# Operator products on row halves with adjacent copies, folds on VectorE alone, expansion by octets, last tap groups channel by channel

## The chip, the cores and the metric

The kernel runs on one core of a Trainium2 chip. Its time is device microseconds (us) of one execution. A core has TensorE (PE, matmuls into PSUM; the profile shows weight loads as PEld), VectorE (DVE), ScalarE (ACT), GpSimd (POOL) and SyncE (SP), which here only issues DMAs. Each engine takes its own program in order; the kernel writes every semaphore wait by hand. A float32 matmul of the program appears in the trace as two instructions, each with a weight load of its own.

## What is computed

A batch of 8 images of 64 channels and 32 x 32 pixels goes through two layers. The first filters the centred spectrum of each image with a 7 x 7 kernel made from that image's own spectrum, the second is a large depthwise convolution with a normalised, gated residual. Cut to what matters:

```python
xf = fftshift(fft2(x, norm='ortho'))                      # layer 0
mag = abs(xf).mean(axis=1)
center = mag[:, h0:h0 + 7, w0:w0 + 7].reshape(B, 49)
params = relu(center @ w1 + b1) @ w2 + b2
kern = _aniso_kernels(params)                             # (B, 7, 7), sums to 1
filt = conv(stacked real and imaginary parts, kern, pad 3)
rr, ii = einsum('bchw,oc->bohw', filt halves, wr)
x = ifft2(ifftshift(rr + i ii), norm='ortho').real + x

y = depthwise_conv(x, dw_w, 17 x 17, pad 8)               # layer 1
y = einsum('oc,nchw->nohw', pw_w, y)
y = gamma * (y - mean) * rsqrt(var + eps) + beta          # over channels and pixels
y = gelu(y); s = mean(y over pixels)
g = sigmoid(silu(s @ fc1.T + fc1_b) @ fc2.T + fc2_b)
out = x + y * g
```

## The kernel before

No Fourier transform of the whole image is made. The filter in the spectrum is, in the pixel domain, one operator per image: a product with a row operator for each image row (block diagonal in groups of four rows, `ops2` in `arena`, 128 x 128 per image and row group) and a correction of low rank that comes from the zero padding (the `hop` operators, 7 x 7 pairs for 16 columns at a time). The work goes through these stages.

Parameters. TensorE takes 49 spectrum values per channel (L666), ScalarE squares them and takes roots (L344, L346), VectorE sums over channels into `center` (L454). Two small layers (L678, ReLU L350, L683) give three parameters per image, added at L459; a chain of small VectorE operations (L463 to L494) gives the exponent, ScalarE `kern` (L361). TensorE sums `kern` (L689) and mixes it into operator coefficients with 18 products (L692), VectorE scales them into `coef` twice (L502): for even columns in partitions 0 to 51 and for odd ones in 64 to 115, in separate column halves, so that the rest of `coef` must be zero.

Projection. The input image and its vertically turned copy (`xr`, by DMA) are added into `even` by VectorE (`fold`, L448) and subtracted into `odd` by GpSimd (L330). `project` (L642) multiplies them with constants into two PSUM banks, which ScalarE copies into `zq` (L374). `keep_warm` (L652) is matmuls of zeros with no other use.

Build. For each of 8 groups of four image columns (`BUILD`) TensorE makes two products of 116 rows and 288 columns (L703) in a pair of banks; three pairs take turns (`pair_banks`), so the product of group i waits for the copies of group i - 3. `evacuate` copies a pair: the correction's part into `hop` (L284, four copies), then the row operators into the diagonal blocks of `ops2` (L290, four copies of 32 partitions and 256 elements). Even groups are copied by VectorE, odd ones by ScalarE; `zq` is ScalarE's too, behind its second group.

The h product (L716), 32 small matmuls of `hop` with `zq`, gives `h`, copied to SBUF at L377 and L510. Then TensorE goes over 4 pairs of images, called maps here: `filtered(b)` (16 matmuls at L731, then the expansion of `h` at L740 into the same banks), and `mixed(b)` (L754), the 1 x 1 mixing, one or two maps behind. VectorE and ScalarE copy `u`, VectorE adds the residual into `x1` (`add_mixed`, L517).

Convolution. 16 steps of two channels (of 32 per half), each 9 shifts of four 64 x 64 matmuls at L785 with Toeplitz weights (`taps`), in 8 groups of 4 channels, 1.15 MB each. SP loads group 4 early, groups 0 to 3 when the last build product is done (they take the place of its constants), group 5 after the h product, groups 6 and 7 (in the room of `ops2`) after all four filtered maps. Then come pointwise products (L794), normalisation, GELU, gates and the output (L618), with nothing in them that the change touches.

Of the kernel before, what the change touches and what calls it, by code (L numbers as in the profile page):

```python
# [8 lines left out]
ALU = mybir.AluOpType  # L9
# [35 lines left out]
HM = Q * XH  # L45
GF = GY // 2
# [4 lines left out]
def constants():  # L51
# [56 lines left out]
    expand = np.zeros((Q, XH, 2, N // 2, XH))  # L108
# [10 lines left out]
    for k in range(2):  # L119
# [4 lines left out]
        "project": project.reshape(P, -1), "expand": expand.reshape(HM, -1),  # L124
# [5 lines left out]
def build(nc, x, x_turned, x_rows, weights, consts, out):  # L130
    ctx = ExitStack()
    with ctx:
# [16 lines left out]
        hop = arena[:, 8192:8192 + 4 * B * HM].rearrange("p (q b m n) -> p q b m n", q=2, b=B, m=2)  # L149
        opc_rows = toep1[:, 0:2048].rearrange("p (x n) -> p x n", x=XH)  # L150
        opc = opc_rows[0:OPK]
# [23 lines left out]
        coef = sb("coef", [OPK, 2, GRP, B])  # L175
        expand = sb("expand", [HM, 2, N // 2, XH])
# [55 lines left out]
        u_psum, u_act, u_dve = sem("u_psum"), sem("u_act"), sem("u_dve")  # L232
# [38 lines left out]

        def pair_banks(i):
            return (6, 0, 4)[i % 3]

        def evacuate(copy, i, pairs_done, rows_done):

            col, bank = BUILD[i], pair_banks(i)
            src = ps[:, bank:bank + 2, 0:2 * GRP * B].rearrange("p k (x g) -> p k x g", x=2)
            o = GY * B
            for qh in range(2):  # L280
                for k in range(2):
                    x = col + 2 * k
                    dst = hop[:, qh, :, x // XH, 0:QP[qh] * XH].rearrange("p b (e x) -> p x e b", x=XH)
                    last = copy(dst[:, x % XH:x % XH + 2], src[:, k, :, o:o + QP[qh] * B].rearrange("p x (e b) -> p x e b", b=B))  # L284
                o += QP[qh] * B
            last.then_inc(pairs_done, 1)
            diag = arena[:, 0:8192].rearrange("p (g n) -> p n g", n=P)
# [49 lines left out]
        def _(act):  # L337
# [20 lines left out]
            act.wait_ge(coef_zero, 2)  # L358
# [18 lines left out]
            nc.scalar.copy(h[0:HM, 0, :], ps[0:HM, 2, :]).then_inc(h_act, 1)  # L377
# [53 lines left out]
        def _(dve):  # L431
# [10 lines left out]
            nc.vector.memset(coef[:], 0.0).then_inc(coef_zero, 1)  # L442
# [7 lines left out]
            fold(0)  # L450
            fold(1)
# [3 lines left out]
            fold(2)  # L455
            fold(3)
# [42 lines left out]
            dve.wait_ge(coef_zero, 2)  # L499
            dve.wait_ge(coef_psum, 1)  # L500
            for k in range(2):
                tt(coef[64 * k:64 * k + JY * COEF, k], ps[0:JY * COEF, 5, 0:GRP * B].rearrange("p (g b) -> p g b", b=B),  # L502
                   norm[:].unsqueeze(1).to_broadcast([JY * COEF, GRP, B]), ALU.mult).then_inc(coef_ready, 1)
# [6 lines left out]
            nc.vector.tensor_copy(h[0:HM, 1, :], ps[0:HM, 3, :]).then_inc(h_dve, 1)  # L510
# [120 lines left out]
        def _(pe):  # L631
            mm = nc.tensor.matmul
            STEPS = 2 * GF * 2

            def project(first, end):


                for step in range(first, end):
                    qh, g, par = step // (2 * GF), step // 2 % GF, step % 2
                    if qh == 0:  # L640
                        pe.wait_ge(even_ready if par else odd_ready, g + 1)
                    last = mm(ps[64 * par:64 * par + 64, 2 + qh, :], proj[:, g, qh, 64 * par:64 * par + 64],  # L642
                              (even if par else odd)[:, g, :], start=g == 0, stop=g == GF - 1)
                if end == STEPS:
# [28 lines left out]
            keep_warm(4)  # L673
# [12 lines left out]
            project(0, STEPS - 4)  # L686
# [8 lines left out]
            project(STEPS - 4, STEPS - 2)  # L695
# [3 lines left out]
            for i, col in enumerate(BUILD):  # L699
                if i >= 3:  # L700
                    pe.wait_ge(built_act if (i - 3) % 2 else built_dve, (i - 3) // 2 + 1)
                for k in range(2):
# [207 lines left out]
```

## Time and profile before

| | us |
|---|---|
| median of 3 timed runs | 131.65 (130.24 to 133.29) |
| the profiled execution | 129.57 |
| its span in the trace | 127.7 |
| PE, PEld busy | 105.1, 79.1 |
| DVE, ACT, POOL busy | 59.0, 39.9, 16.0 |
| mean granted share of TensorE's clock | 0.922 |

The profile shows one execution, which is somewhat shorter than the median of the timed ones. Times inside it count from the start of its span. A row of the timeline names start, length, engine, line, operation, and the output and input tiles; "x4" is the number of instructions in the row. The chain of waits is the work that ended last, followed back from the end; "issue" is time in which the engine waited for nothing that the profile shows. TensorE's clock is granted in full (2.4 GHz) or by half (1.2 GHz).

### The profile page before, as it was taken

How to read it: one execution, taken by the hardware profiler on the slowest of the kernel's cores; microseconds unless marked ns; L12 is line 12 of the kernel's file. 1: busy time of each engine (PE TensorE's matmuls, PEld its weight loads, DVE VectorE, ACT ScalarE, POOL GpSimd, SP SyncE). 2: the span in 40 equal slices, each digit the busy share in tenths (PEclk: the TensorE clock that was granted, in tenths of full speed). 3: DMA queues.
4: the chain of work that ended last, by engine and by line, in shares of the span. 5: the costliest groups of instructions: out<-in, count | busy, mean ns of one | idle time of the engine just before them, and what ended most of it. 6: DMA issues, size and time to landing. Idle time of an engine off the chain costs nothing.

```text
span 127.7 us, 4286 instructions
## 1 busy us (share of the span) xinstructions
PE 105.1 (82%) x1958; PEld 79.1 (62%) x1958; DVE 59.0 (46%) x147; ACT 39.9 (31%) x104; POOL 16.0 (13%) x12
## 2 busy tenths in 40 slices
PE   7999299999789999999998688889899898725410
PEld 7635152464449978879788677889888742304410
DVE  1001997539996201605279960000000487755872
ACT  3102005517899401101100003030030227887810
POOL 8940990000000000000000000000000000112000
PEclk9999955999999999999999999999999999995555
DMA  3999999900004999900099000000000000000475
GB/s 116 369 392 406 457 416 345 357 20 3 0 3 173 410 438 416 404 17 5 0 343 392 14 5 0 5 5 5 5 5 5 5 0 0 0 0 0 172 292 193
DMA packets 5233, 19.77 MB, mean 155 GB/s; under 512 B 720, under 2 KB 1264, under 8 KB 3936
## 3 DMA queue, kind: packets, MB, share of 16 engines
q1 hardware_dynamic: 4880, 19.36, 38.8%
q8 instruction: 15, 0.25, 0.8%
q10 hardware_dynamic: 336, 0.16, 0.5%
q14 instruction: 2, 0.02, 0.0%
HBM read 17.41 MB, written 2.10 MB: 153 GB/s over the span
## 4 chain that ended last, share of the span: by engine, by line
PE 62%; DVE 15%; issue 9%; DMA 6%; SPq 3%; ACT 1%; POOL 1%; POOLq 1%; DVEq 1%; ACTq 0%
PE ps L785 23%; PE ps L642 7%; PE ps L754 6%; PE ps L740 6%; DMA nat<-x_turned 6%; PE ps L731 6%; DVE arena L290 5%; PE ps L716 4%; PE ps L794 4%; SPq L298 3%; DVE nat L618 2%; PE ps L703 2%; DVE arena L284 2%; DVE xadd L549 2%; PE ps L816 1%
## 5 line engine op out<-in xcount | busy, mean ns | idle before, releaser
L785 PE MATMUL ps<-x,toep 64*64 64x112 f32 (+4 forms) x720 | 18.4, 255 | 3.7 <-issue 3.3
L785 PEld LDWEIGHTS ps<-x,toep 64*64 64x64 f32 x720 | 17.3, 132 | 4.8 <-issue 4.3
L335 POOL TENSOR_TENSOR gn<-gn,half 128x5 f32<-128x5 f32 (+1 forms) x2 | 2.0, 1012 | 95.5 <-DVE gn L578 95.5
L785 PE MATMUL ps<-x,arena 64*64 64x112 f32 (+4 forms) x432 | 11.3, 256 | 1.1 <-issue 1.1
L385 ACT COPY x<-ps 128x512 f32<-128x512 f32 x6 | 3.2, 589 | 27.4 <-PE ps L785 27.4
L785 PEld LDWEIGHTS ps<-x,arena 64*64 64x64 f32 x432 | 10.4, 132 | 1.9 <-issue 1.9
L542 DVE COPY x<-ps 128x384 f32<-128x384 f32 x1 | 0.6, 558 | 23.7 <-PE ps L785 23.7
L448 DVE TENSOR_TENSOR x<-x,nat 128x512 f32<-128x512 f32 x4 | 5.5, 1402 | 11.2 <-DMA nat<-x_turned 11.2
L703 PE MATMUL ps<-coef,toep 116*128 116x288 f32 x32 | 9.1, 421 | 1.6 <-DVE arena L290 1.6
L642 PE MATMUL ps<-x,toep 128*64 128x512 f32 x16 | 10.1, 775 | 0.0
L642 PE MATMUL ps<-nat,toep 128*64 128x512 f32 x16 | 10.0, 775 | 0.0
L290 ACT COPY arena<-ps 32x256 f32<-32x256 f32 x16 | 9.5, 597 | 0.1
L290 DVE COPY arena<-ps 32x256 f32<-32x256 f32 x16 | 9.4, 587 | 0.2
L703 PEld LDWEIGHTS ps<-coef,toep 116*128 116x128 f32 x32 | 5.7, 189 | 5.8 <-DVE arena L290 3.4
L794 PE MATMUL ps<-xadd,tail 128*128 128x512 f32 x16 | 7.9, 618 | 1.5 <-DVE xadd L549 1.2
L525 DVE COPY nat<-ps 128x512 f32<-128x512 f32 x4 | 2.8, 692 | 12.1 <-PE ps L740 12.1
L754 PEld LDWEIGHTS ps<-tail,nat 128*64 128x64 f32 x256 | 7.7, 138 | 1.0 <-issue 1.0
L754 PE MATMUL ps<-tail,nat 128*64 128x64 f32 x256 | 8.1, 223 | 0.0
L740 PE MATMUL ps<-expand,front 112*128 112x256 f32 x32 | 8.0, 392 | 0.0
L731 PE MATMUL ps<-arena,x 128*64 128x128 f32 x128 | 7.8, 274 | 0.0
L652 PE MATMUL ps<-const-float32-0.0 64*64 64x128 f32 x144 | 7.2, 363 | 0.8 <-PEq L894 0.8
L539 DVE STREAM_TRANSPOSE x1t<-x 128x512 f32<-128x512 f32 x8 | 7.8, 1047 | 0.0
(121 smaller groups left out, 142.8 us busy)
## 6 DMA issues: line engine op xcount, KB each, us to landing
toep<-w_toep SPq DMA_DIRECT2D x5, 1152.0 KB, 11.2
arena<-w_toep SPq DMA_DIRECT2D x3, 1152.0 KB, 9.0
x<-x_pix SPq DMA_DIRECT2D x8, 256.0 KB, 4.7
xadd<-x_rows SPq DMA_DIRECT2D x1, 2048.0 KB, 16.1
out<-nat SPq DMA_DIRECT2D x8, 256.0 KB, 2.0
nat<-x_turned SPq DMA_DIRECT2D x2, 512.0 KB, 7.8
toep<-c_ops SPq DMA_DIRECT2D x1, 1024.0 KB, 10.9
toep<-c_project SPq DMA_DIRECT2D x1, 512.0 KB, 8.8
```

The costliest lines, as they stand in the source:

```text
L290: last = copy(diag[rows, N * r + col:N * r + col + IXG, :].rearrange("p (k x) g -> p k x g", k=2), src[rows, :, :, 0:GY * B])
L448: tt(even[:, k, :], x0[:, k, :], xr[:, k, :], ALU.add).then_inc(even_ready, 1)
L539: nc.vector.transpose(x1t[:, b, :, :], x1v[:, :, b, :].rearrange("p c g -> p g c")).then_inc(x1t_ready, 1)
L642: last = mm(ps[64 * par:64 * par + 64, 2 + qh, :], proj[:, g, qh, 64 * par:64 * par + 64], (even if par else odd)[:, g, :], start=g == 0, ...
L652: mm(ps[64 * j:64 * j + 64, 6 + r, 0:P], zeros[64 * r:64 * r + 64, 0:64], zeros[64 * r:64 * r + 64, :], start=True, stop=True)
L703: last = mm(ps[:, pair_banks(i) + k, 0:2 * GRP * B], opc[:, col // 2 + k, :], coef[:].rearrange("p k g b -> p (k g b)"), start=True, stop= ...
L716: last = mm(ps[0:n, 2 + m, C * b:C * b + C], hop[:, qh, b, m, 0:n], zq[:, qh, C * b:C * b + C], start=qh == 0 and b == 0, stop=qh == 1, sk ...
L731: mm(ps[C * bh:C * bh + C, NAT[b] + k, P * (g % 4):P * (g % 4) + P], x0[:, g, P * b + C * bh:P * b + C * bh + C], ops2[:, g, 2 * b + bh, : ...
L740: last = mm(o[:, :, 16 * m:16 * m + 16], h[0:HM, m, P * b:P * b + P], expand[:, k, :, :].rearrange("p y x -> p (y x)"), start=False, stop= ...
L754: last = mm(ps[64 * f:64 * f + 64, MIXED[b] + g // 8, 64 * (g % 8):64 * (g % 8) + 64], u[:, b, 64 * g:64 * g + 64], wrv[:, f, :, :], start ...
L785: last = mm(o.rearrange("p (b g) -> p b g", b=B)[:, :, g0:g1], taps(2 * t + j)[rows, 64 * (DELTA - d):64 * (DELTA - d) + 64], x1v[rows, 2 ...
L794: mm(ps[:, Y_BANK[b], :], pw, dwt[:, b, :, :].rearrange("p g x -> p (g x)"), start=True, stop=True).then_inc(y_psum, 1)
```

## The change

The coefficients `coef` lose their zero halves: each row half (partitions 0 to 51 and 64 to 115) now holds one copy of 144 columns, and a build step is four matmuls, two per row half, instead of two of 116 rows. A bank holds the two columns of one parity, so four neighbouring image columns are read from two banks and written next to each other. `evacuate` makes two `hop` copies instead of four and still four row copies; their innermost four elements are neighbours in SBUF and lie in two banks in PSUM. ScalarE copies groups 0, 1, 3, 5 and 7, VectorE 2, 4 and 6, and VectorE copies `zq`, behind group 4.

`hop` is laid out by octets of columns, with one octet from column 0 and one from column 64, so that its weights are 120 and 88 columns wide instead of 112 and 48. `h` then has its two octets in the two row halves, and the expansion of a map is 8 matmuls of 56 rows and 128 columns, in two turns of four: in the first each row half writes one bank, then PE waits for its own semaphore `turned`, and in the second they write the other bank.

Both folds are VectorE's, none GpSimd's: the sum over channels goes ahead of all of them; one pair of folds follows it, one fold stands behind the exponent and five behind `coef`. `project(0)` runs behind the parameter products, `project(1)` to `project(3)` behind build products 2, 3 and 4. `keep_warm` grows from 4 to 6 ahead of `center`, and a `keep_warm(10)` stands behind `project(0)`. Tap groups 6 and 7 are loaded a channel at a time, each behind one of the first eight steps of the convolution. The core of the diff:

```diff
@@ constants, layout
+XO = XH // 2
+HOP_COLS = [64 + Q * XO, 64 + R * XO]
-    expand = np.zeros((Q, XH, 2, N // 2, XH))
+    expand = np.zeros((2, 64, N, XO))
...
-            expand[p, x, :, :, x] = -E[:, p].reshape(2, N // 2)
+            expand[x // XO, XO * p + x % XO, :, x % XO] = -E[:, p]
-        coef = sb("coef", [OPK, 2, GRP, B])
-        expand = sb("expand", [HM, 2, N // 2, XH])
+        coef = sb("coef", [OPK, GRP, B])
+        expand = sb("expand", [P, N, XO])
@@ evacuate
+        ON_DVE = [2, 4, 6]
-            src = ps[:, bank:bank + 2, 0:2 * GRP * B].rearrange("p k (x g) -> p k x g", x=2)
+            src = ps[:, bank:bank + 2, 0:2 * GRP * B].rearrange("p k (i g) -> p g i k", i=2)
             for qh in range(2):
-                for k in range(2):
-                    x = col + 2 * k
-                    dst = hop[:, qh, :, x // XH, 0:QP[qh] * XH].rearrange("p b (e x) -> p x e b", x=XH)
-                    last = copy(dst[:, x % XH:x % XH + 2], src[:, k, :, o:o + QP[qh] * B].rearrange("p x (e b) -> p x e b", b=B))
+                octet = 64 * (col % XH // XO)
+                dst = hop[qh][:, :, col // XH, octet:octet + QP[qh] * XO].rearrange("p b (e x) -> p e b x", x=XO)
+                last = copy(dst[:, :, :, col % XO:col % XO + IXG].rearrange("p e b (i k) -> p e b i k", k=2),
+                            src[:, o:o + QP[qh] * B].rearrange("p (e b) i k -> p e b i k", b=B))
...
-                last = copy(diag[rows, N * r + col:N * r + col + IXG, :].rearrange("p (k x) g -> p k x g", k=2),
-                            src[rows, :, :, 0:GY * B])
+                last = copy(diag[rows, :, N * r + col:N * r + col + IXG].rearrange("p g (i k) -> p g i k", k=2),
+                            src[rows, 0:GY * B])
@@ SP
-            sp.wait_ge(u_psum, B4)
-            for g in range(6, 8):
-                sp.dma_start(tap_rooms[g], dram[g]).then_inc(t_in[g], 16)
+            for c in range(2 * TGROUP):
+                g, k = 6 + c // TGROUP, c % TGROUP
+                sp.wait_ge(ch_done, c + 1)
+                sp.dma_start(tap_rooms[g][:, k, :], dram[g][:, k, :]).then_inc(t_in[g], 16)
@@ POOL
-            nc.gpsimd.memset(arena[:, 0:8192], 0.0).then_inc(ops_zero, 1)
-
-            for g in range(GF):
-                pool.wait_ge(x_in[g], 16)
-                pool.wait_ge(in_xr[g // 2], 16)
-                nc.gpsimd.tensor_tensor(odd[:, g, :], x0[:, g, :], xr[:, g, :], ALU.subtract).then_inc(odd_ready, 1)
+            nc.gpsimd.memset(arena[:, 0:HOP1], 0.0).then_inc(ops_zero, 1)
+
@@ ACT
             for i in range(len(BUILD)):
-                if i % 2:
+                if i not in ON_DVE:
                     act.wait_ge(built, i + 1)
                     evacuate(nc.scalar.copy, i, pairs_act, built_act)
-                if i == 3:
-
-                    act.wait_ge(zq_psum, 1)
-                    for qh in range(2):
-                        last = nc.scalar.copy(zq[:, qh, :], ps[:, 2 + qh, :])
-                    last.then_inc(zq_ready, 1)
@@ DVE
-            nc.vector.memset(coef[:], 0.0).then_inc(coef_zero, 1)
...
+            def fold_odd(k):
+                dve.wait_ge(x_in[k], 16)
+                dve.wait_ge(in_xr[k // 2], 16)
+                tt(odd[:, k, :], x0[:, k, :], xr[:, k, :], ALU.subtract).then_inc(odd_ready, 1)
...
-            fold(0)
-            fold(1)
             dve.wait_ge(mag_ready, 1)
...
-            fold(2)
-            fold(3)
+            fold(0)
+            fold_odd(0)
...
             tt(g(19), g(14), g(15), ALU.add).then_inc(expo_ready, 1)
+            fold(1)
             dve.wait_ge(ksum_psum, 1)
...
+            fold_odd(1)
+            for k in range(2, GF):
+                fold(k)
+                fold_odd(k)
             dve.wait_ge(ops_zero, 1)
-            for i in range(len(BUILD)):
-                if i % 2 == 0:
-                    dve.wait_ge(built, i + 1)
-                    evacuate(nc.vector.tensor_copy, i, pairs_dve, built_dve)
+            for i in ON_DVE:
+                dve.wait_ge(built, i + 1)
+                evacuate(nc.vector.tensor_copy, i, pairs_dve, built_dve)
+                if i == 4:
+                    dve.wait_ge(zq_psum, 1)
+                    for qh in range(2):
+                        last = nc.vector.tensor_copy(zq[:, qh, :], ps[:, 2 + qh, :])
+                    last.then_inc(zq_ready, 1)
@@ PE
-            keep_warm(4)
+            keep_warm(6)
...
-            project(0, STEPS - 4)
+            project(0)
+            keep_warm(10)
...
-                for k in range(2):
-                    last = mm(ps[:, pair_banks(i) + k, 0:2 * GRP * B], opc[:, col // 2 + k, :],
-                              coef[:].rearrange("p k g b -> p (k g b)"), start=True, stop=True)
+                for step in range(2):
+                    for k in range(2):
+                        rows = slice(64 * k, 64 * k + JY * COEF)
+                        last = mm(ps[:, pair_banks(i) + k, GRP * B * step:GRP * B * step + GRP * B], opc_rows[rows, col // 2 + step, :],
+                                  coef[rows, :, :].rearrange("p g b -> p (g b)"), start=True, stop=True)
                 last.then_inc(built, 1)
-                if i == 2:
-                    project(STEPS - 2, STEPS)
+                if 2 <= i <= 4:
+                    project(i - 1)
...
-                for k in range(2):
-                    o = ps[:, NAT[b] + k, :].rearrange("p (y x) -> p y x", x=N)
-                    for m in range(2):
-                        last = mm(o[:, :, 16 * m:16 * m + 16], h[0:HM, m, P * b:P * b + P],
-                                  expand[:, k, :, :].rearrange("p y x -> p (y x)"), start=False, stop=m == 1,
-                                  skip_group_check=True)
-                last.then_inc(u_psum, 1)
+                expanded(b, 0)
+
+            def expanded(b, turn):
+
+                for m in range(2):
+                    for k in range(2):
+                        o = (k + turn) % 2
+                        x = XH * m + XO * o
+                        out_map = ps[:, NAT[b] + k, :].rearrange("p (y x) -> p y x", x=N)[:, :, x:x + XO]
+                        last = mm(out_map, h[64 * o:64 * o + Q * XO, m, P * b:P * b + P],
+                                  expand[64 * o:64 * o + Q * XO, N // 2 * k:N // 2 * k + N // 2, :].rearrange("p y x -> p (y x)"),
+                                  start=False, stop=turn == 1, skip_group_check=True)
+                last.then_inc(u_psum if turn else turned, 1)
+
+            def finished(b):
+
+                pe.wait_ge(turned, b + 1)
+                expanded(b, 1)
```

`finished(b)` is called right behind each `filtered(b)`.

## Rows read from the trace of the kernel before

**Rows 1.** The page: clock granted in 40 slices, and one DMA issue

```profile
PEclk9999955999999999999999999999999999995555
...
toep<-c_project SPq DMA_DIRECT2D x1, 512.0 KB, 8.8
```

**Rows 2.** The chain that ended last, in order of time: start, length, what

```profile
4.95 7.36 DMA nat<-x_turned
...
14.70 0.42 DVE center L454
...
38.73 5.24 PE ps L716 x63
...
45.78 1.92 PE ps L740 x8
...
69.93 1.48 issue
71.41 3.24 PE ps L785 x128
74.65 0.48 issue
```

**Rows 3.** Stretches: length, busy (instructions) by engine, clock, DMA share, GB/s

```profile
14.00:15.00 1.00, 0.00 (x0) 0.00 (x0) 1.00 (x2) 0.00 (x0) 1.00 (x2) 1.00 1.07 449
...
16.00:17.00 1.00, 1.00 (x9) 0.91 (x6) 1.00 (x2) 0.00 (x0) 1.00 (x1) 0.50 1.06 451
```

**Rows 4.** The timeline from 11 to 28 us: start, length, engine, line

```profile
11.72 1.11 PE L652 MATMUL ps<-const-float32-0.0 64*64 64x128 f32 x32
11.83 0.38 ACT L346 ACTIVATE front<-ps 128x256 f32<-128x256 f32 x1 [0.85 <-PE ps L672]
...
12.46 6.79 POOL L330 TENSOR_TENSOR nat<-x,nat 128x512 f32<-128x512 f32 x4 [4.76 <-DMA nat<-x_turned]
...
16.09 1.21 PEld L683 LDWEIGHTS ps<-hid,net 32*113 32x113 f32 x6 [0.33 <-ACT hid L350]
...
18.04 0.17 DVE L459 TENSOR_TENSOR par<-ps,net 113x24 f32<-113x24 f32 x1
...
18.25 1.03 DVE L463 SCALAR_TENSOR_TENSOR geo<-par 113x16 f32<-113x16 f32 x1
...
23.81 0.17 DVE L494 TENSOR_TENSOR geo<-geo 113x8 f32<-113x8 f32 x1
...
25.13 0.90 PEld L692 LDWEIGHTS ps<-kern,toep 113*52 113x52 f32 x17
...
26.32 0.63 DVE L502 TENSOR_TENSOR coef<-ps,norm 52x144 f32<-52x144 f32 x2 [0.59 <-PE ps L692]
...
27.07 2.72 PEld L703 LDWEIGHTS ps<-coef,toep 116*128 116x128 f32 x12 [0.87 <-issue]
```

**Rows 5.** Line L448, the folds of VectorE: ns min/median/max, first and last start

```profile
L448 DVE TENSOR_TENSOR x<-x,nat x4: 691/1584/1750, 12.4 to 16.4; 128x512 f32<-128x512 f32 x4
```

**Rows 6.** The timeline at the first evacuation, VectorE

```profile
28.41 0.71 DVE L284 COPY arena<-ps 128x112 f32<-128x112 f32 x4 [1.46 <-PE ps L703]
29.02 2.39 DVE L290 COPY arena<-ps 32x256 f32<-32x256 f32 x4
```

**Rows 7.** Groups by line and shape: busy us, mean ns, idle before and releaser

```profile
L731 PE MATMUL ps<-arena,x 128*64 128x128 f32 x128 | 7.8, 274 | 0.0
...
L385 ACT COPY x<-ps 128x512 f32<-128x512 f32 x6 | 3.2, 589 | 27.4 <-PE ps L785 27.4
...
L525 DVE COPY nat<-ps 128x512 f32<-128x512 f32 x4 | 2.8, 692 | 12.1 <-PE ps L740 12.1
...
L542 DVE COPY x<-ps 128x384 f32<-128x384 f32 x1 | 0.6, 558 | 23.7 <-PE ps L785 23.7
```

**Rows 8.** The timeline in the h product, TensorE

```profile
38.57 0.81 PE L716 MATMUL ps<-zq,arena 128*112 128x64 f32 x7
...
40.29 1.24 PE L716 MATMUL ps<-zq,arena 128*48 128x64 f32 x16
```

More of the change, by code:

```diff
@@ L123, in constants @@
         "dft": dft.reshape(P, -1), "early": early, "mix": mix2.reshape(P, -1), "ops": ops2.reshape(P, -1),
-        "project": project.reshape(P, -1), "expand": expand.reshape(HM, -1),
+        "project": project.reshape(P, -1), "expand": expand.reshape(P, -1),
         "gmean": np.full((P, P), 1 / P),
@@ L148, in build @@
         ops2 = arena[:, 0:8192].rearrange("p (g b n) -> p g b n", g=GY, b=B)
-        hop = arena[:, 8192:8192 + 4 * B * HM].rearrange("p (q b m n) -> p q b m n", q=2, b=B, m=2)
+        HOP0 = 8192 + 2 * B * HOP_COLS[0]
+        HOP1 = HOP0 + 2 * B * HOP_COLS[1]
+        hop = [arena[:, 8192:HOP0].rearrange("p (b m n) -> p b m n", b=B, m=2),
+               arena[:, HOP0:HOP1].rearrange("p (b m n) -> p b m n", b=B, m=2)]
         opc_rows = toep1[:, 0:2048].rearrange("p (x n) -> p x n", x=XH)
-        opc = opc_rows[0:OPK]
         proj = toep1[:, 2048:3072].rearrange("p (g q n) -> p g q n", g=GF, q=2)
@@ L231, in build @@
         h_psum, h_act, h_dve = sem("h_psum"), sem("h_act"), sem("h_dve")
-        u_psum, u_act, u_dve = sem("u_psum"), sem("u_act"), sem("u_dve")
+        turned, u_psum, u_act, u_dve = sem("turned"), sem("u_psum"), sem("u_act"), sem("u_dve")
         x1_psum, x1_ready = sem("x1_psum"), sem("x1_ready")
@@ L270, in build @@
         HIDDEN_BANK, GATE_BANKS = 0, [1, 2]
+        ON_DVE = [2, 4, 6]
+        BY_DVE = [sum(j in ON_DVE for j in range(i + 1)) for i in range(len(BUILD))]
+        BY_ACT = [sum(j not in ON_DVE for j in range(i + 1)) for i in range(len(BUILD))]
         def pair_banks(i):
@@ L366, in _ @@
             for i in range(len(BUILD)):
-                if i % 2:
+                if i not in ON_DVE:
                     act.wait_ge(built, i + 1)
                     evacuate(nc.scalar.copy, i, pairs_act, built_act)
-                if i == 3:
-                    act.wait_ge(zq_psum, 1)
-                    for qh in range(2):
-                        last = nc.scalar.copy(zq[:, qh, :], ps[:, 2 + qh, :])
-                    last.then_inc(zq_ready, 1)
             act.wait_ge(h_psum, 1)
-            nc.scalar.copy(h[0:HM, 0, :], ps[0:HM, 2, :]).then_inc(h_act, 1)
+            nc.scalar.copy(h[0:HOP_COLS[0], 0, :], ps[0:HOP_COLS[0], 2, :]).then_inc(h_act, 1)
             for b in range(B4):
@@ L632, in _, with project @@
             mm = nc.tensor.matmul
[L633 to L644, printed above, removed]
+            def project(g):
+                for qh in range(2):
+                    for par in range(2):
+                        if qh == 0:
+                            pe.wait_ge(even_ready if par else odd_ready, g + 1)
+                        last = mm(ps[64 * par:64 * par + 64, 2 + qh, :], proj[:, g, qh, 64 * par:64 * par + 64],
+                                  (even if par else odd)[:, g, :], start=g == 0, stop=g == GF - 1)
+                if g == GF - 1:
                     last.then_inc(zq_psum, 1)
@@ L700, in _ @@
                 if i >= 3:
-                    pe.wait_ge(built_act if (i - 3) % 2 else built_dve, (i - 3) // 2 + 1)
-                for k in range(2):
-                    last = mm(ps[:, pair_banks(i) + k, 0:2 * GRP * B], opc[:, col // 2 + k, :],
-                              coef[:].rearrange("p k g b -> p (k g b)"), start=True, stop=True)
+                    if i - 3 in ON_DVE:
+                        pe.wait_ge(built_dve, BY_DVE[i - 3])
+                    else:
+                        pe.wait_ge(built_act, BY_ACT[i - 3])
+                for step in range(2):
[3 more added lines that the diff above has]
+                                  coef[rows, :, :].rearrange("p g b -> p (g b)"), start=True, stop=True)
                 last.then_inc(built, 1)
-                if i == 2:
-                    project(STEPS - 2, STEPS)
+                if 2 <= i <= 4:
+                    project(i - 1)
             pe.wait_ge(zq_ready, 1)
             for m in range(2):
-                pe.wait_ge(pairs_act, len(BUILD) // 4 * (m + 1))
-                pe.wait_ge(pairs_dve, len(BUILD) // 4 * (m + 1))
+                pe.wait_ge(pairs_act, BY_ACT[len(BUILD) // 2 * (m + 1) - 1])
+                pe.wait_ge(pairs_dve, BY_DVE[len(BUILD) // 2 * (m + 1) - 1])
                 for qh in range(2):
-                    n = QP[qh] * XH
+                    n = HOP_COLS[qh]
                     for b in range(B):
-                        last = mm(ps[0:n, 2 + m, C * b:C * b + C], hop[:, qh, b, m, 0:n], zq[:, qh, C * b:C * b + C],
+                        last = mm(ps[0:n, 2 + m, C * b:C * b + C], hop[qh][:, b, m, 0:n], zq[:, qh, C * b:C * b + C],
                                   start=qh == 0 and b == 0, stop=qh == 1, skip_group_check=True)
@@ L719, in _ @@
             pe.wait_ge(in_tail, 16 * len(TAIL))
[L720 to L721 removed]
+            pe.wait_ge(built_act, BY_ACT[-1])
+            pe.wait_ge(built_dve, BY_DVE[-1])
             def filtered(b):
@@ L759, in _ @@
             filtered(0)
+            finished(0)
             filtered(1)
+            finished(1)
             mixed(0)
             filtered(2)
+            finished(2)
             mixed(1)
             filtered(3)
+            finished(3)
             mixed(2)
@@ L774, in _ @@
                 if 2 * t % TGROUP == 0:
-                    pe.wait_ge(t_in[2 * t // TGROUP], 16)
+                    group = 2 * t // TGROUP
+                    pe.wait_ge(t_in[group], 16 if group < 6 else 16 * TGROUP)
                 if t == STEPS_T - 1:
```

12 lines of the change are left out of this document (4 added, 8 removed).

## The prediction

> **What bounds the kernel now.** I read the page first, for the engines and slices. TensorE (PE) is full nearly everywhere, and its clock row shows two half-speed stretches, slices 5 and 6 and the last four [rows 1]. Then I read the chain that ended last, in order of time: it says which work sets the end in each stage [rows 2]. Five stages matter. (a) To 27.1 us, the parameter network: the chain waits for the turned image (7.36 us of DMA), then VectorE (DVE) folds it before it reduces `center` at 14.70. The products of L703 start at 27.07 [rows 2, 4]. (b) 28.4 to 38.7, the build: three banks pass between the products and two copying engines, and the chain is DVE copy after copy [rows 2, 6]. (c) 38.7 to 44.0, the h product. (d) To 67, four maps in turn: filtered, expansion (1.92 us each), mixed. (e) The depthwise convolution, with a stop after each 128 matmuls: 0.48 us as a rule, 1.48 us once, at 69.93 [rows 2]. Behind 101 us nothing is changed.
>
> **Stage a, parameters.** `mag` is ready at 11.83 + 0.38 = 12.21 [rows 4]. DVE spent the time to 14.70 in folds that shared with GpSimd (POOL): alone a fold takes 0.69, beside POOL's (12.46 to 19.25) up to 1.75 [rows 4, 5]. Now `center` comes first: 12.28 to 12.69. PE is not free then: `keep_warm(6)` is 48 instructions where 32 took 1.11 with their tail, 0.11 for four [rows 4], so it is issued by about 13.1. From there the hidden product, its ReLU and `keep_warm(2)` go as before, and the six parameter products run at full clock (113 columns of weights at 0.1 each; at half clock they took 0.19). They end at about 14.8. The add of L459 stood at 18.04 because a fold was ahead of it; now the two folds that are ahead (0.6 each) end at 14.0, so it starts at 14.85. L463 took 1.03 beside POOL's last fold; its equals take 0.17, a further 0.86 [rows 4]. The exponent that ended at 23.98 ends at 19.9, and `kern` is written at 20.4. Meanwhile PE waits for the projection constants (SP issues them behind the two turned halves, from 4.95 at some 0.5 each, so at 6.0, and they land 8.8 later: about 15 [rows 1, 2]), does `project(0)` (4 slots of 512 columns, at L703's 0.23 for 288 some 0.42 each) and `keep_warm(10)` (20 groups of four, 0.11 each), and is free at 19.2: the weight sum no longer waits behind 512-column products. Eighteen mixing products take 1.0, the two coefficient products of DVE 0.63 [rows 4]: `coef` is ready at 22.5, products at 22.6 instead of 27.07. One fold (0.6) lies before the sum of `kern`, in a wait. POOL's larger memset (6.9 x 11520/8192 = 9.7 us) ends by 10.6 and holds nobody. The dropped memset of `coef` (0.3, at 0.9 us) was hidden.
>
> **Stage b, copies.** Neighbours in a row cost 1.05 ns an element on DVE ((692 - 558)/128 from L525 and L542) over a fixed 0.15, and less on ScalarE (ACT), whose L385 moves 512 in 589 ns. Scattered columns cost 1.75: L290 takes 0.60 for 256 [rows 6, 7]. So a row copy of 256 goes from 0.60 to about 0.43 (DVE) and 0.38 (ACT), and the hop copies from four in 0.61 to two of 224 and 96 elements in 0.33. One evacuation: 3.02 before; 0.33 + 4 x 0.43 = 2.06 on DVE, 1.85 on ACT after (ACT's pace before is taken as the same 3.0). The lower bound is this, the upper is 2.9, if adjacency does nothing. I take the lower: L385 and L542 have the same form, four or three neighbours written from strided PSUM. The Trainium skill (SBUF — State Buffer, on its cachelines) says four float32 in one 16-byte line are free, but also that any PSUM pattern that isn't contiguous slows matmuls down. The new source steps between two banks at each element, so the page's second half speaks against this edit. The trace has no such slowing at a stride of 128 [rows 7]; by the first half the stage is as I sum it, by the second it is the last rival.
>
> **Stage b, products.** A product is now four of 144 columns on 52-row halves, eight instructions in four pairs. If both halves run at once, a pair takes 0.12 and a product 0.49 (before 0.97). In the convolution 64 x 64 quarters run at 25 ns an instruction, 0.10 for four [rows 2]; one alone with its some 110 columns would need about that, so four positions do run together. Whether a full 128-column weight load of one half also overlaps the other's isn't shown: bounds 0.12 and 0.23 a pair. I take 0.12. Now the order, with PE in program order. Products 0, 1, 2: 22.6 to 24.1; ACT starts on product 0 at 23.45 and ends it at 25.3, and product 1 at 27.15. PE puts `project(1)` (1.75) behind product 2, `project(2)` behind 3, `project(3)` behind 4: product 3 at 26.0, product 4 at 28.4, product 5 only at 30.9. So ACT, done with 3 at 29.0, idles to 31.75, takes 5 to 33.6 and 7 to 35.45. DVE, held by five folds after `coef` (5 x 0.6), starts product 2 at 25.6, ends 27.7; product 4 at 29.25 to 31.3; zq behind it to 32.6; then 6. The h product therefore starts at 32.7 instead of 38.7, set by PE's projections and zq, no longer by copies. If copies gained nothing the same walk gives 34.4, 1.7 later.
>
> **Stage c.** Weight columns set its pace: sixteen instructions of 112 columns took 1.72 (38.57 to 40.29), about 0.105 each behind the first, and the 48-column ones 0.056, so 0.77 ns a column [rows 2, 8]. With 120 and 88 columns: 0.111 and 0.087, 32 of each, 6.3 us instead of 5.24. `filtered(0)` starts at about 39.1 instead of 44.0 (38.73 + 5.24): **-4.9 us** for a to c. All evacuations are done by then.
>
> **Stage d.** Before, 8 instructions of 256 columns in 1.92 a map. After, 16 of 128 columns, in pairs: by 0.77 ns a weight column 0.117 a pair, 0.94 in all. New is the wait on `turned`: PE waits for its own last matmul, with the second turn and all later work behind it, and ACT's and DVE's u copies wait for that. No row shows it; bounds: nothing, and a 128-column product's whole length from start to end (0.27, L731 [rows 7]) and the 0.12 from the end of `coef` to the next weights [rows 4], together 0.4. I take 0.3. The Trainium skill (TensorEngine Tiling (Array Packing), Key Properties) says a change of tiling mode drains PE. The shape already changes twice a map and its cost, about 0.2, lies in the 1.92 (eight at L703's pace, 0.23 x 256/288, are 1.64 [rows 4]); that number of changes stays. Sum 1.44 a map, four maps: **-1.9 us** (bounds -3.1 and, if halves take turns, +1.9).
>
> **Stage e.** The 1.48 stop fell while 2.4 MB of taps (groups 6 and 7) were arriving; the later ones are 0.48. Each stop ends 128 matmuls: I read it as an instruction fetch, late behind these taps. Now those taps come as 8 transfers of 0.29 MB, one after each of the first eight steps, the last at mid-stage and needed four or more steps later. That takes away 1.0 and may make four later fetches a little late, 0 to 1.5 together, taken as 0.3: **-0.7 us**. Groups 0 to 5 are issued six us sooner and have landed long before. On SP only outputs stand behind the new waits.
>
> **The clock.** Before, PE had no work from 12.9 to 15.2, the clock fell to 1.2 GHz in slice 5 and came back at the end of slice 6, near 22, after some five us of full work [rows 1, 3, 4]. That idle stretch now shrinks, but PE lies idle or with tiny products from 19.2 to 22.6. I expect the fall to move there, about 3.5 us at half speed from 22 or 23. Products 0 to 2 then take 1.5 us longer and the start of `project(1)` a bit: **+1.6 us**, on the path, because PE's order sets the end of b.
>
> **Sum.** -4.9 - 1.9 - 0.7 + 1.6 = -5.9 against the profiled execution's 129.57 (span 127.7 and 1.9 around it), so 123.7. The median of the three timed runs is 2.1 above the profiled one; carried to it, 131.65 - 5.9 = 125.7 us.
>
> **Rivals.**
> 1. The clock does not fall in b: 1.6 less, 124.1. For it: 18 small products lie in the gap. Against: the like gap before. 0.23.
> 2. It falls before `project(0)`, or stays down some seven us as before: `keep_warm(10)` then ends at 22.9, or `project(1)` runs at half speed too; 1.3 to 2.4 more, 127 to 128. 0.15.
> 3. Adjacency doesn't pay (the edit does not do what it says): 1.7 more, 127.4. 0.08.
> 4. Row halves take turns: 0.5 a product, five of them on PE's path, and 3.8 in d, about 6 more: 131.7, no change. Against: the convolution. 0.07.
> 5. Slower than before: element reads from two PSUM banks are slow. An evacuation has 1344 elements, ACT has five, and `filtered(0)` waits for all. It comes later than before by more than d and e give when 23.45 + 5 E > 44.0 + 2.6, E over 4.6 us, which is 3 ns an element. At twice the scattered price, 3.5 ns, E is 5.3: 50.1 instead of 44.0, and 131.65 + 6.1 - 2.6 = 135.2 in all. Against: L385 and L542. 0.05.
>
> **Numbers.** The forecast has 0.42. Range 122.5 to 129.0: it takes in the first three rivals and the bounds of d and e, and leaves out the last two and a little. About 2% is what a measurement of this kernel can tell from no change, so faster is under 129.0: 0.42 + 0.23 + 0.15 + 0.08, less 0.03 for their upper ends, 0.85; same 0.10; slower 0.05.
>
> **What would show it.** `center` at 12.3; the add of L459 near 14.9; the first product near 22.6; a row copy at 0.38 to 0.43; ACT idle before its fourth evacuation; zq ending near 32.6 (34.2 with the fall) and the h product lasting 6.3; 1.4 us between a map's last filtered product and the next work; the first stop of the convolution near 0.5. It is wrong if the clock row is low elsewhere, if row copies stay at 0.6, if pairs of halves start 0.23 apart, or if the convolution's stops grow.

## The result, and the profile after

The changed kernel takes 125.06 us (median of 4 runs, 124.77 to 127.19), the kernel before 130.94 (4 runs, 128.86 to 133.29): a ratio of 0.972, 95% interval 0.965 to 0.979. The ratio, here and below, takes only executions in the faster of the two states in which any kernel is found, the medians take all, so it is not their quotient (0.955 here). Timed again beside the experiments it gave 0.944 (0.930 to 0.957) and 0.955 (0.946 to 0.963). The profiled execution has 125.24 us and a span of 123.4, against 129.57 and 127.7: 4.3 us less, where 5.9 were forecast.

The page after: busy time, and the clock by slices of 3.1 us, to set beside [rows 1].

```profile
PE 102.3 (83%) x2118; PEld 79.6 (64%) x2118; DVE 53.5 (43%) x138; ACT 36.5 (30%) x100; POOL 12.0 (10%) x8
...
PEclk9999999756999999999999999999999999995555
```

The chain that ended last, after, to set beside [rows 2]: start, length, what.

```profile
12.43 1.49 PE ps L658 x48
...
15.47 0.19 DVE par L459
...
23.10 3.25 PE ps L714 x24
26.35 3.56 PE ps L648 x8
29.91 0.69 PE ps L714 x8
30.60 1.87 PE ps L648 x8
...
35.42 1.30 DVE zq L515 x2
...
36.77 6.08 PE ps L727 x64
42.84 1.90 PE ps L742 x32
44.74 0.67 PE ps L757 x8
45.41 0.04 issue
45.45 0.72 PE ps L757 x8
...
64.16 8.07 PE ps L812 x328
72.23 0.66 issue
```

The stage from 23 to 37 us is no longer copy after copy but TensorE's products (L714) and projections (L648), then zq. Three products took 3.25 us and `project(1)` 3.56; later a product took 0.69 and a projection 1.87. The reason stands in the stretches, by the columns of [rows 3]:

```profile
22.00:23.00 1.00, 0.21 (x5) 0.11 (x3) 0.62 (x3) 0.53 (x2) 0.00 (x0) 0.95 1.12 447
23.00:24.00 1.00, 0.90 (x8) 0.93 (x10) 1.00 (x2) 0.00 (x0) 0.00 (x0) 0.50 1.01 415
...
29.00:30.00 1.00, 1.00 (x6) 0.16 (x4) 0.00 (x0) 0.00 (x0) 0.00 (x0) 0.64 0.00 0
```

The clock is at 1.2 GHz from 22.9 to 29.7, right where the build begins. Groups by line and shape, after, to set beside [rows 6, 7] and the 0.60 of a row copy before:

```profile
L298 ACT COPY arena<-ps 32x256 f32<-32x256 f32 x20 | 7.3, 363 | 0.2
...
L298 DVE COPY arena<-ps 32x256 f32<-32x256 f32 x12 | 5.0, 418 | 0.1
```

Where the 4.3 us came from, by the two chains: `filtered(0)` starts at 42.84 instead of 43.97 (-1.1, forecast -3.3 with the clock's fall in it); the maps take 20.95 instead of 22.84 (-1.9, forecast -1.9); the convolution 32.9 instead of 34.0 (-1.1, forecast -0.7); the rest, unchanged, 0.2 less. So one thing is to be explained: the early stages gave 2.2 us less than forecast.

### The profile page after: what moved, and what is told of

It reads as the page before. It is cut to its first block, busy times and chain, and to the rows that moved or that the text cites. A ratio compares the mean times of both kernels' runs of the same rounds, so it can differ in the third digit from the quotient of the medians.

```text
span 123.4 us, 4595 instructions
## 1 busy us (share of the span) xinstructions
PE 102.3 (83%) x2118; PEld 79.6 (64%) x2118; DVE 53.5 (43%) x138; ACT 36.5 (30%) x100; POOL 12.0 (10%) x8
## 4 chain that ended last, share of the span: by engine, by line
PE 66%; DVE 14%; issue 8%; DMA 4%; SPq 2%; ACT 1%; POOL 1%; POOLq 1%; DVEq 1%; ACTq 0%
PE ps L812 24%; PE ps L776 6%; PE ps L742 6%; PE ps L727 5%; PE ps L757 4%; DMA x<-x_pix 4%; PE ps L648 4%; PE ps L821 4%; PE ps L714 4%; DVE nat L626 2%; PE ps L658 2%; PE ps L672 2%; DVE xadd L557 2%; PE ps L843 1%; SPq L306 1%
## 5 line engine op out<-in xcount | busy, mean ns | idle before, releaser
L812 PE MATMUL ps<-x,toep 64*64 64x112 f32 (+4 forms) x720 | 18.2, 255 | 2.5 <-issue 2.1
L658 PE MATMUL ps<-const-float32-0.0 64*64 64x128 f32 x240 | 9.9, 322 | 0.8 <-PEq L921 0.8
L658 PEld LDWEIGHTS ps<-const-float32-0.0 64*64 64x64 f32 x240 | 8.6, 163 | 2.3 <-issue 2.3
L648 PE MATMUL ps<-nat,toep 128*64 128x512 f32 x16 | 9.4, 719 | 0.5 <-DMA toep<-c_project 0.5
L334 POOL MEMSET arena<- 128x11520 f32 x1 | 9.7, 9697 | 0.0
L648 PE MATMUL ps<-x,toep 128*64 128x512 f32 x16 | 9.4, 719 | 0.0
L714 PEld LDWEIGHTS ps<-coef,toep 52*128 52x128 f32 x64 | 5.6, 240 | 4.1 <-issue 4.1
L298 ACT COPY arena<-ps 32x256 f32<-32x256 f32 x20 | 7.3, 363 | 0.2
L714 PE MATMUL ps<-coef,toep 52*128 52x144 f32 x64 | 6.5, 357 | 0.9 <-DVE coef L502 0.9
L742 PEld LDWEIGHTS ps<-arena,x 128*64 128x64 f32 x128 | 6.9, 137 | 0.2
```

The costliest lines, as they stand in the source:

```text
L298: last = copy(diag[rows, :, N * r + col:N * r + col + IXG].rearrange("p g (i k) -> p g i k", k=2), src[rows, 0:GY * B])
L334: nc.gpsimd.memset(arena[:, 0:HOP1], 0.0).then_inc(ops_zero, 1)
L658: mm(ps[64 * j:64 * j + 64, 6 + r, 0:P], zeros[64 * r:64 * r + 64, 0:64], zeros[64 * r:64 * r + 64, :], start=True, stop=True)
L714: last = mm(ps[:, pair_banks(i) + k, GRP * B * step:GRP * B * step + GRP * B], opc_rows[rows, col // 2 + step, :], coef[rows, :, :].rearra ...
L742: mm(ps[C * bh:C * bh + C, NAT[b] + k, P * (g % 4):P * (g % 4) + P], x0[:, g, P * b + C * bh:P * b + C * bh + C], ops2[:, g, 2 * b + bh, : ...
L812: last = mm(o.rearrange("p (b g) -> p b g", b=B)[:, :, g0:g1], taps(2 * t + j)[rows, 64 * (DELTA - d):64 * (DELTA - d) + 64], x1v[rows, 2 ...
```

## Experiments

**The yardstick**, the changed kernel itself, timed twice more: a0 together with the first three kernels below, a1 together with "Half of the h product early" and the kernel behind it. The other five were timed with the kernel before alone beside them, and are set against the changed kernel by their ratios to it (0.972, 0.944 and 0.955 for the changed kernel).

> The changed kernel itself, once more, as the yardstick for the kernels beside it. Both theories below: a ratio to the kernel before of 0.965 to 0.979, with the clock falling near 22.9 us and coming back near 29.7, and the h product starting near 36.8.

> The changed kernel again, as the yardstick for the two beside it: ratio to before 0.94 to 0.975, 121 to 125 us, with one or two half-speed stretches' length (3.4 or 6.8 us) in the build.

122.78 us, 0.944 (0.930 to 0.957), and 124.49, 0.955 (0.946 to 0.963). In both traces the clock fell for 3.4 us only (24.0 to 27.4, and 23.3 to 26.7). The stretches of a0:

```profile
24.00:26.00 2.00, 2.00 (x20) 1.78 (x16) 2.00 (x4) 1.66 (x6) 0.00 (x0) 0.50 0.49 200
26.00:28.00 2.00, 2.00 (x8) 0.67 (x8) 1.97 (x6) 1.94 (x7) 0.00 (x0) 0.65 0.06 23
```

From the first build product to the h product they took 12.10 and 12.09 us, the first trace, whose fall lasted 6.8 us, 13.67. So the length of the fall differs from execution to execution, and 3.4 us more of it cost 1.6. What decides the length is not shown.

**Keeping TensorE busy up to the build.**

```diff
             project(0)
-            keep_warm(10)
+            keep_warm(16)
...
             last.then_inc(coef_psum, 1)
+            keep_warm(4)
```

> keep_warm(16) behind project(0) instead of 10, and keep_warm(4) behind the mixing products, so that PE has work until coef is ready. Clock theory: the 2.2 us that stages a to c gave less than forecast are the long half-speed stretch, 22.9 to 29.7, and the forecast's own 1.6 too; with the gap filled the clock stays at 2.4 GHz in the build, project(1) takes 1.75 instead of 3.56, zq is ready near 33.3 instead of 36.7, and the time is about 3 us under the changed kernel's, ratio to before near 0.95. Order theory (the rival): PE's program order and DVE's five folds set the build, not the clock; then zq ends no sooner than 35.5 and the time is within 1 us of the changed kernel's.

The chain of this kernel:

```profile
22.29 1.05 PE ps L658 x32
23.34 1.67 PE ps L715 x24
25.01 1.87 PE ps L648 x8
...
32.39 1.30 DVE zq L515 x2
...
33.73 6.08 PE ps L728 x64
```

Its stretch from 24 to 26 us:

```profile
24.00:26.00 2.00, 2.00 (x24) 1.28 (x22) 2.00 (x4) 1.83 (x6) 0.00 (x0) 1.00 0.40 160
```

No fall: three products in 1.67, and the h product at 33.73, 10.46 us behind the start of the first build product, which the timeline has at 23.27 (12.1 with a short fall, 13.7 with the long one). The clock theory holds for the build, the order theory is out (zq ended at 33.7, not 35.5). But the whole took 122.27 us, 0.944 (0.934 to 0.954), no better than the yardstick beside it. The sum "3 us under the changed kernel" was wrong in two ways. It was taken against the long fall, and beside a short one only 1.6 us were to be had. And in the profiled execution this was lost in the convolution, which lasted 34.4 us, with 5.0 in eight stops, against 31.8 with 2.7 in seven in a0. In a1, the same kernel as a0, it lasted 32.9 with 3.8, so a good part of that difference comes without any edit. Why the stops grew isn't settled; a shift of the instruction fetches against the tap transfers, by the 80 instructions added, is an argument only. So what the clock costs in the build is shown by the traces; the time of this kernel does not show it.

**Scattered copies**: the same copies with the old order of elements.

```diff
-                last = copy(diag[rows, :, N * r + col:N * r + col + IXG].rearrange("p g (i k) -> p g i k", k=2),
-                            src[rows, 0:GY * B])
+                last = copy(diag[rows, :, N * r + col:N * r + col + IXG].rearrange("p g (i k) -> p i k g", k=2),
+                            src[rows, 0:GY * B].rearrange("p g i k -> p i k g"))
```

The `hop` copies are split and reordered in the same way.

> The same elements are copied in the old order, innermost index over operators, so that writes are scattered and reads of PSUM contiguous; nothing else differs. Copy theory: a row copy takes 0.60 instead of 0.36 to 0.43, an evacuation 2.9 instead of 1.9 to 2.2. As PE is the bound while the clock is low, little of it is on the path: 0.5 to 1.7 us slower than the changed kernel. Rival, that adjacency is worth nothing because copies aren't the bound any more: within 0.3 us.

```profile
L299 ACT COPY arena<-ps 32x256 f32<-32x256 f32 x20 | 12.1, 603 | 0.2
L299 DVE COPY arena<-ps 32x256 f32<-32x256 f32 x12 | 7.1, 593 | 0.1
```

124.38 us against 122.78, 0.965 (0.959 to 0.971). The element order alone makes 0.60 us of 0.36 to 0.42 in a row copy, and with a short fall in both traces the way from the first product to the h product is 12.96 instead of 12.10 (with four `hop` copies again instead of two). Copy theory: 0.9 us on the path of the trace, 1.6 by the medians, both within its 0.5 to 1.7.

**Row halves in turn**: only the loops exchanged, `for k` outside, in the build and in `expanded`.

```diff
-                for step in range(2):
-                    for k in range(2):
+                for k in range(2):
+                    for step in range(2):
                         rows = slice(64 * k, 64 * k + JY * COEF)
...
-                for m in range(2):
-                    for k in range(2):
+                for k in range(2):
+                    for m in range(2):
                         o = (k + turn) % 2
```

> The loops of the build products and of the expansions are exchanged, so that matmuls of the same row half follow each other and the halves take turns; the same products otherwise. If the gain of row halves is that neighbours of different halves run at once, a build product takes some 0.9 instead of 0.5 at full clock and an expansion turn about 0.7 to 0.9 instead of 0.45: 4 x 2 x 0.3 to 0.45 = 2.4 to 3.6 us in the expansions and about 1 to 2 us in the build, 3 to 5 us slower than the changed kernel, so about as slow as before. Rival, that TensorE finds the pairs whatever the order, by taking later instructions ahead: within 0.5 us.

Weight loads of one expansion turn, in this kernel:

```profile
44.62 0.53 PEld L757 LDWEIGHTS ps<-expand,front 56*128 56x128 f32 x8 [0.17 <-issue]
```

and in the changed kernel:

```profile
44.67 0.52 PEld L757 LDWEIGHTS ps<-expand,front 56*128 56x128 f32 x8 [0.17 <-issue]
```

The same: eight loads of 128 columns in 0.53 us, in four pairs that start about 0.11 apart, and from the first to the h product 12.16 us. The rival won as far as time goes: the order of the program is worth nothing here. The rows do not name the row half of a load. But loads of 112 columns on all rows came 0.105 apart one by one [rows 8], and here two come in that time, so it is argued, not shown, that each pair has one load of either half although two matmuls of one half stand first in the program. This edit, then, did not take the concurrency away, and what the concurrency is worth wasn't measured by it. 124.19 us, 0.955 (0.947 to 0.964); its interval overlaps the yardstick's.

**Odd folds on GpSimd again**, the even ones where the change has them.

```diff
+            for g in range(GF):
+                pool.wait_ge(x_in[g], 16)
+                pool.wait_ge(in_xr[g // 2], 16)
+                nc.gpsimd.tensor_tensor(odd[:, g, :], x0[:, g, :], xr[:, g, :], ALU.subtract).then_inc(odd_ready, 1)
...
-            fold_odd(0)
...
-            fold_odd(1)
             for k in range(2, GF):
                 fold(k)
-                fold_odd(k)
```

> GpSimd makes the odd folds again, VectorE's even ones stay where the change put them. Contention theory: center stays early, but GpSimd's four folds (1.7 us each, 12.9 to 19.7) run beside VectorE's small operations and hold single ones up by 0.9 to 1.6 us each, as one was at L463 before; the exponent ends 2 to 4 us later than 20.5 and the time is 2 to 4 us above the changed kernel. Rival: the small operations wait once, 0.9 us, and the build, where VectorE now has only three folds behind coef, gives it back: within 1 us.

VectorE's timeline in it:

```profile
15.83 1.07 DVE L466 SCALAR_TENSOR_TENSOR geo<-par 113x16 f32<-113x16 f32 x1
16.93 1.18 DVE L467 TENSOR_TENSOR geo<-geo 113x8 f32<-113x8 f32 x1
18.15 0.17 DVE L468 SCALAR_TENSOR_TENSOR par<-geo,par 113x8 f32<-113x8 f32 x1
```

Two small operations last 0.9 and 1.0 us longer beside GpSimd's folds than without them (0.17 each), `kern` comes 1.9 us later behind `center`, and TensorE, idle for longer, then has the clock low for 10.2 us (22.5 to 32.7). From the first build product to the h product it takes 13.7 us, as with the long fall. 126.86 us, 0.980 (0.973 to 0.987). Contention theory: taking the odd folds off GpSimd is worth some 2 us by itself, and up to 1.6 more through the clock, where the changed kernel's fall is the short one.

**The clock in the kernel before**: its `keep_warm(4)` ahead of `center` made `keep_warm(15)`.

> The kernel before with keep_warm(15) instead of 4 ahead of center, so that TensorE has work from 11.7 to 15 us and nothing else differs. Clock theory: the clock does not fall at 15.7, the projections take 0.43 a slot from the start and end before kern instead of after it, and the weight sum starts 0.6 us sooner; the rest of the fall was hidden behind the parameter chain: 0.6 to 1.2 us faster than before, ratio 0.991 to 0.995. Rival, the fall cost nothing before: within 0.3 us.

129.78 us, 1.001 (0.996 to 1.007): nothing. The clock stayed up, and the weight sum waited no longer, but 15 were too many and held the hidden product up by 1.2 us, behind which a fold on VectorE kept the add of L459 at 18.2 all the same. The first build product came 0.36 us sooner. So the fall before lay nearly hidden, and what it cost does not show in the time; the same fall inside the build is not hidden.

**More projection ahead of the build.**

```diff
             fold(0)
             fold_odd(0)
+            fold(1)
+            fold_odd(1)
...
             project(0)
-            keep_warm(10)
+            project(1)
+            keep_warm(8)
...
             last.then_inc(coef_psum, 1)
+            keep_warm(4)
...
-                if 2 <= i <= 4:
-                    project(i - 1)
+                if 2 <= i <= 3:
+                    project(i)
```

> An attempt at a better kernel: a second pair of folds ahead of the parameters, project(1) behind project(0) with keep_warm(8) behind it, keep_warm(4) behind the mixing, so only project(2) and project(3) stand in the build. The parameters start 0.35 us later, the build loses one projection of 1.75 us from TensorE's order and the clock stays up. By the clock theory and the order of the build: the h product starts near 32.5 instead of 35.5 to 36.8, 1 us ahead of the kernel with more keep_warm alone, 3 to 4 us under the changed kernel if the convolution's stops stay at 3 us in all. If the stops grow as they did with more keep_warm (5.0 in all), only 1 to 2 us.

Stretches of it:

```profile
30.00:32.00 2.00, 0.79 (x14) 0.57 (x10) 1.96 (x6) 1.62 (x6) 0.00 (x0) 1.00 0.00 0
32.00:34.00 2.00, 1.34 (x14) 1.13 (x14) 1.97 (x6) 1.29 (x5) 0.00 (x0) 1.00 0.25 32
34.00:36.00 2.00, 2.00 (x15) 2.00 (x15) 1.41 (x4) 0.74 (x3) 0.00 (x0) 0.61 0.75 271
...
40.00:48.00 8.00, 8.00 (x60) 7.55 (x61) 0.69 (x1) 0.59 (x1) 0.00 (x0) 0.50 1.01 420
```

Two steps of the expectation failed. The h product began at 33.42, 10.47 us behind the first build product, as with more `keep_warm` alone (10.46), where 1 us less was expected: one projection less in TensorE's order gained nothing, since the h product waits for zq, copied by VectorE behind its second group. And TensorE, relieved of a projection, was idle for half of 30 to 34, and the clock fell at 34.4 for 13.7 us: the h product took 10.5 us instead of 6.1. 128.14 us, 0.987 (0.978 to 0.996), by the ratios 2 us or more slower than the changed kernel. I had looked for idle time ahead of the build only.

**Half of the h product early.** Two edits on top of that kernel: zq is copied behind VectorE's first evacuation, and TensorE does the h product's first half ahead of build product 7.

```diff
-                if i == 4:
+                if i == 2:
                     dve.wait_ge(zq_psum, 1)
...
             for i, col in enumerate(BUILD):
+                if i == 7:
+                    pe.wait_ge(zq_ready, 1)
+                    hopped(0)
...
-            pe.wait_ge(zq_ready, 1)
-            for m in range(2):
+            hopped(1)
```

`hopped(m)` is the old loop's body for one `m`.

> The kernel with more projection early, which left TensorE idle from 29.8 to 32.1 and then ran the h product at half speed, with two edits: VectorE copies zq behind its first evacuation instead of its second, and TensorE does the first half of the h product between build products 6 and 7, while the copies go on. Clock theory: no idle stretch of over 1.5 us is left in the build, the clock stays up, the second half of the h product starts near 35, filtered(0) near 38 instead of 41.5 (changed kernel) and 43.8 (the kernel without these edits): about 3 us under the changed kernel, ratio to before 0.92 to 0.94. If something else than idle time made the clock fall there, it falls again and the time is 125 us or more.

```profile
30.00:32.00 2.00, 2.00 (x28) 1.85 (x29) 1.98 (x5) 1.08 (x5) 0.00 (x0) 1.00 0.00 0
32.00:34.00 2.00, 2.00 (x23) 2.00 (x23) 1.93 (x7) 1.04 (x3) 0.00 (x0) 1.00 0.00 0
34.00:36.00 2.00, 1.41 (x19) 1.13 (x17) 1.58 (x4) 0.54 (x3) 0.00 (x0) 1.00 0.00 0
```

No fall, `filtered(0)` at 39.1 instead of 41.3 in a1. 120.60 us against 124.49, 0.933 (0.928 to 0.939) against 0.955 (0.946 to 0.963): the better kernel, by 2.3%. The two edits were made together, so what each is worth, and which of them keeps the clock up, is not told apart.

**The same with `keep_warm(4)` ahead of `center`.**

> The same with keep_warm(4) ahead of center instead of 6. In every trace of the changed kernel the hidden product started 0.54 us after center was ready, behind keep_warm. If this is on the path, everything behind starts 0.4 to 0.5 us sooner and the kernel is 0.3 to 0.5 us faster than the one beside it; if the clock needs the two more, it falls in the parameter stage and the kernel is 0 to 2 us slower.

120.95 us, 0.927 (0.918 to 0.936): no difference that can be told. The hidden product did start at once (0.52 us behind the start of `center`, instead of 0.97), but the add of L459 stood at 16.03 instead of 16.09, behind the second pair of folds. So the two more were not needed for the clock, and cost nothing here.

**Taps loaded whole**, the old wait for `u_psum` and two transfers, in the changed kernel and in the better one.

> The changed kernel with tap groups 6 and 7 loaded whole, as before the change. Fetch theory: the first stop of the convolution grows by the lateness of one instruction fetch behind 2.4 MB, to 1.2 to 1.6 us, and the next three shrink to at most 0.5, as no transfers lie beside them: the stops' sum changes by -0.5 to +0.5 us and the time stays within 0.7 us of the changed kernel. If loading by channel is worth the 0.7 us that was forecast, it is 0.7 us or more slower.

> The kernel with half of the h product early, whose clock stays up in the build, with tap groups 6 and 7 loaded whole behind the last filtered map, as before the change. With the clock's variation gone from the build the taps' own worth should show better than beside the changed kernel: if loading by channel is worth the 0.7 us that was forecast, this one takes 0.5 to 1.5 us more (121.1 to 122.1 against 120.6, ratio to before 0.937 to 0.945), with one stop of 1.2 to 1.5 us at the start of the convolution. If the stops only move, within 0.4 us.

The chain of the first in the convolution:

```profile
62.92 1.93 PE ps L810 x72
64.86 1.32 issue
66.18 3.31 PE ps L810 x128
69.48 0.15 issue
69.63 3.28 PE ps L810 x128
72.91 0.12 issue
```

124.91 us, 0.962 (0.953 to 0.972), against the yardstick's 0.944 and 0.955; and 122.10, 0.946 (0.938 to 0.955), against 0.933. The first stop is long again and the next ones are short; the stops' sum is 3.0 where the changed kernel had 3.8, 2.7 and 3.8, and the convolution lasts 32.7 us, against 32.9, 31.8 and 32.9 there and 34.0 before the change. The convolution of the second kernel lasted 32.8 us against 32.2; its profiled execution is the longer by another 1.3 us, by which an image part came late at its start. So the times lean to loading by channel, and the traces say that the stops mostly move; what it is worth, between 0 and some 2 us, stays open.

## Why the prediction was right, and where it wasn't

The time lay in the range (125.06; 122.5 to 129.0, forecast 125.7) and on the side that had 0.85. Step by step:

- **Stage a, parameters.** Right in its mechanism, 0.5 us off. `center` was reduced at 12.88 instead of 12.28, since the image's last part, and with it TensorE's first products, came 0.6 us later than in the trace of before. That varies by itself: over the traces of the changed kernel and its variants `center` starts at 12.5 to 14.6. From there all intervals hold: add of L459 at 15.47, first build product at 23.10 (forecast 14.85 and 22.6).
- **Copies.** Forecast 0.38 and 0.43, measured 0.363 and 0.418. The Trainium skill (SBUF — State Buffer, on its cachelines) has four float32 of one line free, and the trace agrees (0.60 where the columns are scattered). Its warning on PSUM patterns is on matmuls; in these copies a change of bank at each element cost nothing, and the rival built on it is out. What adjacency is worth on the path was put at 1.7 us (34.4 against 32.7); the kernel with scattered copies shows 0.9 in its trace.
- **Row halves.** 0.12 a pair was right in size: a product at full clock took 0.69 with its change of shape, three in a row 1.67. That the two halves of a pair run at once is read from the starts; no run took it away.
- **The clock.** Direction and place right, and the cause too, as the kernel with the gap filled had no fall; the term of **+1.6 us** was mis-sized for this execution: +3.2. The forecast walk without a fall gave 10.1 us from the first product to the h product, and the trace without a fall has 10.46, those with 3.4 us of half speed 12.1, that with 6.8 13.67. The profiled execution was rival 2's (0.15), while two of the three traces of this kernel were the forecast's. Of the 2.2 us that a to c gave less, 1.6 are this, 0.5 the input and 0.4 the walk itself (10.46 against 10.1); the h product gave 0.2 back.
- **The h product.** 6.08 against 6.3.
- **Stage d.** A map's expansion: 0.67 + 0.04 + 0.72 = 1.43 instead of 1.92, forecast 1.44, and all four -1.9. The wait on `turned` costs little: 0.34 us from the last start of the first turn to the first of the second.
- **Stage e.** -1.1 against -0.7 in the profiled execution. The long stop went (0.66 instead of 1.48), as forecast; but with the taps loaded whole, where it came back (1.32), the convolution was still 1.3 us shorter than before the change, and the stops' sum (3.0) lay within the changed kernel's 2.7 to 3.8. So the gain is there, and the forecast's reason for it, the channel transfers, is not shown. Stops before summed to 4.4 us; why all kernels but the one with more `keep_warm` have less stays open.
- **Median.** That 125.06 lies so near to 125.7 is partly luck. The sum was carried to the median by the 2.1 us between median and profiled execution of the kernel before; of the changed kernel the median lies 0.2 below the profiled execution. That gave back 2.3 us, more than the 1.6 that were missed between the profiled executions (4.3 for 5.9). As a ratio the forecast was -4.5%, measured -2.8%, and -5.6% and -4.5% in the later timings.

## What to carry to other kernels

Work that is moved leaves a hole where it was, and a hole in TensorE's stream can halve its clock in the stage behind it: here after 12.9 to 15.2 before the change, after 20.1 to 23.1 with tiny products in it, and after half-busy 30 to 34 in one variant. Look for every idle stretch in the order you plan, not only in the one you mend. Fill it with work of the same kernel (half of the next product) before you fill it with zeros: from `center` to `filtered(0)` it took 25.8 us so (with zq copied sooner as well), and 27.3 with zeros. A fall that lay beside a chain on another engine cost nothing that the time shows; in a stage that TensorE bounds it cost about half its length (1.6 of 3.4 us, 3.2 of 6.8).

## What was not expected of the hardware

- The half-speed stretch had another length in executions of one kernel (3.4 and 6.8 us); that alone is 1.6 us of scatter.
- The order of the two row halves in the program did not matter: in either order eight weight loads of 128 columns took 0.52 to 0.53 us, in pairs.
- Stops of the convolution varied from 0.11 to 1.06 us with the same taps and steps, and their sum from 2.7 to 5.0 us between kernels that differ only ahead of it, from 2.7 to 3.8 in one and the same kernel.
